# DVE prepares earlier; taps of B and C move to ACT and POOL, bias rows and h_lo to DVE

## The chip, the core and the metric

One core of a Trainium2 chip runs the whole program. The metric is the device time of one execution in microseconds (us). PE is TensorE, DVE is VectorE, ACT is ScalarE, POOL is GpSimd, SP issues most of the DMAs.

## What is computed

Four images of 128 channels and 1024 tokens go through a group norm, a one-head self-attention with a residual, and then a Mamba-2 block with a squeeze-and-excite gate and a second residual. The reference, cut to what matters:

```python
h = group_norm(x, gn_w, gn_b)                                   # 8 groups
q, k, v = split(einsum('bnc,oc->bno', h_flat, qkv_w) + qkv_b, 3)
attn = softmax(einsum('bnc,bmc->bnm', q, k) * C ** -0.5)
x = proj(einsum('bnm,bmc->bnc', attn, v)) + proj_b + x

u = layer_norm(x) * norm_g + norm_b
zxbcdt = einsum('bld,ed->ble', u, in_w)
z, xBC, dt = zxbcdt[..., :128], zxbcdt[..., 128:384], softplus(zxbcdt[..., -4:] + dt_bias)
xBC = silu(causal_depthwise_conv(xBC, conv_w, taps=4) + conv_b)  # xs: 128, B: 64, C: 64 channels
def step(state, inp):                                            # over the 1024 tokens, 4 heads
    state = state * exp(dt_t * A) + (dt_t * x_t) * B_t
    return state, einsum('bhpn,bn->bhp', state, C_t)
y = (scan(step) + Dp * xs) * silu(z)
out = einsum('bld,ed->ble', y * rsqrt(mean(y * y) + EPS) * rms_w, out_w)
x = x + out * sigmoid(se2(relu(se1(mean(out)))))
```

## The kernel before

Every step of the program has a name (`S0a` is the first half row of scores of batch a, `T` the transposes of the probabilities, `PV` their product with the values), and one list, ORDER, says in which order each engine issues its own steps. The attention of one batch is interleaved with the Mamba block of the batch before it, and only the last batch's Mamba block has no attention beside it. The recurrence is done in chunks of 128 tokens by matmuls, with scans on DVE for the decay matrices L and the states. Work comes in halves of 512 tokens, mostly as tiles of 128x512. The convolution of four taps is one scaled copy on ACT and three multiply-adds on DVE for each half of xs (`conv_x`) and of B and C together (`conv_bc`). The engines meet through semaphores only, and PSUM banks are assigned step by step in ORDER (the number behind `@`).

Of the kernel before, what the change touches and what calls it, by code (L numbers as in the profile page):

```python
# [5 lines left out]
F32 = mybir.dt.float32  # L6
# [5 lines left out]
P = 128  # L12
# [47 lines left out]
gn_stats0 gn_mm10 vp_mm gn_dev0 gn_mm20 kq_mm gn_ve0 vp_ev gn_pow0 gn_aff0 win_s h_hi0a xob0a h0a h_hi1a h_lo0a h1a  # L60
kq_ev Q0a h_lo1a V0a@0 q_hi0a gn_bs3 Q1a q_lo0a q_hi1a gn_bs1 S0a v0a V1a@1 q_lo1a v1a gn_bs2 S1a win_mm max0a
gn_stats1 exp0a gn_mm11 exp1a S2a T0a@1 S3a pT0a T1a@1 max1a PV0a pT1a gn_dev1 PV1a exp2a exp3a T2a@1 alog S4a win_ev
pT2a gn_mm21 S5a inv0a res0a T3a@0 max2a PV2a pT3a gn_ve1 PV3a exp4a gn_pow1 exp5a xob0b S6a inv1a gn_aff1 T4a@0
stats0a res1a S7a stats1a pT4a wo_s h0b T5a@1 max3a PV4a pT5a xob1a PV5a exp6a h1b S8a inv2a res2a exp7a T6a@1 S9a
pT6a T7a@0 max4a PV6a pT7a stats2a PV7a exp8a exp9a T8a@0 inv3a res3a S10a pT8a stats3a ln_ve0a T9a@1 S11a ln_pow0a
pT9a PV8a max5a xob1b u_tok0a PV9a xob0c exp10a UT0a@2 inv4a exp11a res4a T10a@1 S12a pT10a S13a T11a@0 max6a PV10a
pT11a PV11a exp12a exp13a S14a inv5a u0a res5a T12a@1 h_hi0b Dt0a@2 pT12a h_lo0b S15a dt_x0a T13a@0 max7a h_hi1b
InX0a@1 h_lo1b stats4a PV12a exp14a pT13a T14a@1 Q0b pT14a sp_exp0a PV13a exp15a q_hi0b Q1b inv6a stats5a raw_x0a sp0a
q_lo0b V0b@1 q_hi1b sp1a sp2a conv_x0a q_lo1b S0b sp3a InZ0a@0 sp4a res6a sp5a S1b sp6a zv0a T15a@0 zt0a max0b PV14a
pT15a conv_x1a PV15a exp0b exp1b conv_x2a T0b@0 S2b sp7a pT0b sp8a inv7a conv_x3a v0b S3b res7a th_x0a T1b@0 max1b  # L70
V1b@1 stats6a InBC0a@1 exp2b stats7a ln_ve1a exp3b S4b ln_pow1a v1b Cum0a@0 raw_bc0a S5b gate0a dA0a pT1b T2b@1 cd0a
# [90 lines left out]
def build(nc, x, x_tok, vecs, qkv_w, proj_wT, proj_b, in_wT, out_wT, se1_wT, se2_wT, out):  # L162
    x_d = x.rearrange("b c h w -> b c (h w)")

    with ExitStack() as ctx:
# [206 lines left out]
        def gated(b, n):  # L372

            return x_all[:, b * TOKENS + n * HALF:b * TOKENS + (n + 1) * HALF].rearrange("p (i c) -> p i c", i=QUAD)

        def wait_h_lo(eng, b, k):

            wait(eng, h_lo0_ready, 0, k if b == 0 else 2)
# [864 lines left out]
```

## Time and profile before

| | us |
|---|---|
| time, median of 2 runs (318.26 to 318.42) | 318.34 |
| the profiled execution, its own time | 318.17 |
| its span in the profile | 316.4 |
| PE busy | 276.6 (87%) |
| DVE busy | 247.8 (78%) |
| ACT busy | 193.2 (61%) |
| POOL busy | 110.5 (35%) |

The granted clock and the busy tenths of the span in 40 slices of 7.9 us:

```profile
PE   0399999999998999899999999999999888689662
...
DVE  4675753686899699669899798898998989988613
...
POOL 6000212204005113610355127153671177447661
PEclk9999999999999999999999999999999999855795
```

A digit is the busy share of a slice in tenths. The span is the profiled execution from its first to its last recorded instruction. Instructions of one engine run in the order of the program, so a busy share of all the span is a mean over stages with different limits. The chain of waits is followed back from the last instruction: each piece is what the one behind it waited for.

### The profile page before, as it was taken

The numbers are of one execution on the slowest core, as the hardware profiler recorded it, in microseconds if no ns is written. First come the engines' busy times: TensorE is split into PE (matmuls) and PEld (weight loads), VectorE is DVE, ScalarE is ACT, GpSimd is POOL, SyncE is SP. The second block draws the span as 40 slices with busy tenths as digits, with TensorE's granted clock in tenths as the row PEclk, the third lists the DMA queues.
The fourth block names the chain that finished last, engine by engine and source line by source line (L and its number), as shares of the span: only waits on it lengthen the run. The fifth ranks groups of instructions, "written<-read, shape, count | busy, mean of one in ns | idle before, by whom it ended". The sixth has DMA issues, their size and how long they took to land.

```text
span 316.4 us, 6092 instructions
## 1 busy us (share of the span) xinstructions
PE 276.6 (87%) x1982; PEld 231.7 (73%) x1982; DVE 247.8 (78%) x541; ACT 193.2 (61%) x379; POOL 110.5 (35%) x125
## 2 busy tenths in 40 slices
PE   0399999999998999899999999999999888689662
PEld 0388888788777987798877797768798865567551
DVE  4675753686899699669899798898998989988613
ACT  1335567779688875885866746747676566551230
POOL 6000212204005113610355127153671177447661
PEclk9999999999999999999999999999999999855795
DMA  6900000000000000000000000000000001000002
GB/s 205 398 10 0 2 0 3 0 2 0 2 1 1 2 2 1 0 2 1 3 2 0 0 2 0 4 35 0 2 0 34 2 3 66 2 1 0 35 1 99
DMA packets 3786, 7.32 MB, mean 23 GB/s; under 512 B 651, under 2 KB 1580, under 8 KB 3756
## 3 DMA queue, kind: packets, MB, share of 16 engines
q1 hardware_dynamic: 3212, 6.72, 5.7%
q8 instruction: 17, 0.28, 0.4%
q10 hardware_dynamic: 544, 0.21, 0.2%
q14 instruction: 13, 0.11, 0.1%
HBM read 4.83 MB, written 2.10 MB: 22 GB/s over the span
## 4 chain that ended last, share of the span: by engine, by line
PE 51%; DVE 23%; issue 13%; POOL 6%; ACT 5%; DVEq 1%; POOLq 0%; ACTq 0%
PE mamba L998 17%; PE scores L998 13%; PE attn_out L998 11%; PE turn L1070 6%; DVE L L932 4%; DVE neg_max L841 3%; DVE pre L881 2%; PE turn L998 2%; ACT probs L571 1%; PE mamba L1088 1%; PE mamba L1135 1%; DVE res L852 1%; POOL y_rstd L514 1%; DVE BC L905 1%; POOL th L505 1%
## 5 line engine op out<-in xcount | busy, mean ns | idle before, releaser
L998 PE MATMUL attn_out<-values,pT 128*128 128x129 f32 x512 | 66.6, 276 | 1.5 <-ACT pT L577 0.6
L998 PEld LDWEIGHTS attn_out<-values,pT 128*128 128x128 f32 x512 | 62.9, 191 | 5.7 <-issue 3.5
L577 ACT ACTIVATE pT<-turn 128x512 f32<-128x512 f32 x64 | 37.8, 595 | 24.0 <-PE turn L1070 23.9
L841 DVE TENSOR_REDUCE neg_max<-scores 128x1 f32<-128x1024 f32 x32 | 39.0, 1218 | 14.5 <-PE scores L998 14.2
L571 ACT ACTIVATE probs<-scores,neg_max 128x512 f32<-128x512 f32 x64 | 42.3, 686 | 10.4 <-DVE neg_max L841 9.9
L932 DVE TENSOR_TENSOR_SCAN L<-mamba,ident 128x512 f32<-128x512 f32 x32 | 38.5, 1213 | 2.3 <-PE mamba L998 2.3
L1070 PE MATMUL turn<-ident,probs 128*128 128x128 f32 x256 | 38.4, 273 | 1.1 <-ACT pT L577 0.9
L1070 PEld LDWEIGHTS turn<-ident,probs 128*128 128x128 f32 x256 | 30.5, 141 | 8.8 <-issue 5.0
L881 DVE SCALAR_TENSOR_TENSOR pre<-raw,vec,pre 128x512 f32<-128x512 f32 x48 | 36.0, 755 | 1.0 <-ACT pre L604 0.8
L998 PE MATMUL scores<-h_hi,q_hi 128*128 128x512 f32 x64 | 29.8, 466 | 1.5 <-ACT probs L571 0.9
L488 POOL TENSOR_TENSOR xend<-xdt,to_end 128x512 f32<-128x512 f32 x8 | 9.6, 1195 | 46.5 <-DVE to_end L939 26.0
L998 PE MATMUL scores<-h_hi,q_lo 128*128 128x512 f32 x64 | 25.5, 399 | 0.0
L998 PE MATMUL scores<-h_lo,q_hi 128*128 128x512 f32 x64 | 25.4, 396 | 0.0
L998 PE MATMUL mamba<-u,winC 128*128 128x512 f32 x48 | 24.8, 602 | 0.2
L481 POOL TENSOR_TENSOR gate<-gate,zv 128x512 f32<-128x512 f32 x16 | 21.1, 1322 | 7.5 <-ACT zv L627 6.5
L505 POOL TENSOR_TENSOR th<-th,sq 128x384 f32<-128x384 f32 (+1 forms) x8 | 9.9, 1231 | 34.0 <-DVE th L961 33.9
L944 DVE TENSOR_TENSOR L<-L,mamba 128x512 f32<-128x512 f32 x32 | 20.7, 676 | 0.0
L470 POOL TENSOR_TENSOR ln_rstd<-ln_var,neg_half 128x4 f32<-128x4 f32 x8 | 8.1, 1013 | 32.2 <-DVE ln_var L863 32.0
L509 POOL TENSOR_TENSOR xs<-y,gate 128x512 f32<-128x512 f32 x8 | 10.2, 1275 | 17.6 <-DVE y L968 17.6
L998 PE MATMUL mamba<-dA_head,pick_chunk 128*128 128x512 f32 x32 | 16.1, 516 | 0.2
L998 PEld LDWEIGHTS scores<-h_hi,q_hi 128*128 128x128 f32 x64 | 12.2, 191 | 4.4 <-issue 2.6
L514 POOL TENSOR_TENSOR y_rstd<-ms,neg_half 128x4 f32<-128x4 f32 x8 | 9.0, 1119 | 15.9 <-DVE ms L971 15.7
(188 smaller groups left out, 589.1 us busy)
## 6 DMA issues: line engine op xcount, KB each, us to landing
res<-in_x_tok SPq DMA_DIRECT2D x4, 512.0 KB, 8.1
out<-res SPq DMA_DIRECT2D x8, 256.0 KB, 2.0
x_all<-in_x SPq DMA_DIRECT2D x3, 512.0 KB, 8.0
x_all<-in_x SPq DMA_DIRECT2D x2, 256.0 KB, 3.1
winT<-in_in_wT SPq DMA_DIRECT2D x1, 194.0 KB, 6.5
wqkv<-in_qkv_w ACTq DMA_DIRECT2D x1, 192.0 KB, 3.7
wpT<-in_proj_wT SPq DMA_DIRECT2D x1, 64.0 KB, 3.6
ob_row<-in_proj_b SPq DMA_DIRECT2D x1, 64.0 KB, 5.6
```

The costliest lines, as they stand in the source:

```text
L481: pool.tensor_tensor(gate[:, half], gate[:, half], zv[:, half], ALU.add if part else ALU.mult).then_inc(gate_ready.sem, 1)
L505: pool.tensor_tensor(yo[:, part], yo[:, part], dx[:, part], ALU.add).then_inc(yo_dx_ready.sem, 1)
L509: pool.tensor_tensor(y2[:, half], y[:, half], gate[:, half], ALU.mult).then_inc(y2_ready.sem, 1)
L514: pool.tensor_tensor(y_rstd[:, four], ms[:, four], neg_half[:, four], ALU.pow).then_inc(y_rstd_ready.sem, 1)
L571: act.activation(probs[:, i % 2, half_of(h)], scores[:, half_of(h)], ACT.Exp, bias=neg_max[:, i:i + 1]).then_inc(exp_done.sem, 1)
L577: act.activation(pT[:, i % 2, QUAD * h:QUAD * (h + 1), :], bank[:, :].rearrange("p (a b) -> p a b", a=QUAD), ACT.Copy).then_inc(pT_ready.s ...
L841: V.tensor_reduce(neg_max[:, n:n + 1], scores[:, :], AX.X, ALU.max, negate=True).then_inc(max_ready.sem, 1)
L881: V.scalar_tensor_tensor(pre[:, k, half_of(n)], raw[:, k, n * HALF + j:(n + 1) * HALF + j], vec[:, at + j:at + j + 1], pre[:, k, half_of(n ...
L932: V.tensor_tensor_scan(L[:, HEADS * n:HEADS * (n + 1), :].rearrange("p a b -> p (a b)"), bank[:, :], ident4[:, :, :].rearrange("p a b -> p ...
L944: V.tensor_tensor(M[:, HEADS * n:HEADS * (n + 1), :], L[:, HEADS * n:HEADS * (n + 1), :], bank[:, tile(c)].unsqueeze(1).broadcast_to([P, H ...
L998: return T.matmul(o, w, v, start=start, stop=stop)
L1070: last = T.transpose(bank[:, tile(c)], probs[:, i % 2, tile(QUAD * h + c)], ident[:, :])
```

## The change

ORDER is a new list. DVE's preparations (copies of the identity, masks) wait for the first constant alone instead of for all of them, and DVE waits for the others behind them. h of the first batch is computed on DVE instead of ACT. The bias row is added to the residual (`xob`) on DVE for all batches, not only the first, and so is `h_lo`. Each of the three further taps of B and C is a scaled copy on ACT (`term`) and an add on POOL; terms go to the free half of `th` or of `x_all`. The last gate product (`g` of the second half of the last batch) runs on DVE, and the last batch's pooled sum reads its four tiles by four matmuls, without the pairwise sum on POOL (`os`). Two new steps of PE, `warm3` and `warm10`, are 3 and 10 matmuls of the identity whose result isn't used.

```diff
-gn_stats0 gn_mm10 vp_mm gn_dev0 gn_mm20 kq_mm gn_ve0 vp_ev gn_pow0 gn_aff0 win_s h_hi0a xob0a h0a h_hi1a h_lo0a h1a
-kq_ev Q0a h_lo1a V0a@0 q_hi0a gn_bs3 Q1a q_lo0a q_hi1a gn_bs1 S0a v0a V1a@1 q_lo1a v1a gn_bs2 S1a win_mm max0a
...
+gn_stats0 vp_mm gn_mm10 gn_dev0 vp_ev gn_mm20 xob0a warm3 kq_mm xob1a gn_ve0 kq_ev gn_pow0 gn_aff0 h0a h_hi0a h1a
+h_hi1a h_lo0a h_lo1a warm10 Q0a win_s Q1a q_hi0a gn_bs3 win_mm q_hi1a q_lo0a q_lo1a V0a@0 gn_bs1 S0a v0a S1a gn_bs2
...
+        def term(b, n, j):
+
+            return th[:, 1, half_of(n)] if j % 2 else x_all[:, b * TOKENS + n * HALF:b * TOKENS + (n + 1) * HALF]
...
         @block.gpsimd
-                elif kind == "xob" and b > 0:
...
-                elif kind == "h_lo" and b > 0:
...
+                elif kind == "conv_bc" and n % TAPS:
+                    n, j = divmod(n, TAPS)
+                    wait(pool, tap0["bc"], b, n + 1)
+                    wait(pool, term_ready, b, PAD * n + j)
+                    wait(pool, tap["bc"], b, PAD * n + j - 1)
+                    pool.tensor_tensor(pre[:, 1, half_of(n)], pre[:, 1, half_of(n)], term(b, n, j), ALU.add
+                                       ).then_inc(tap["bc"].sem, 1)
...
-                elif kind == "g":
+                elif kind == "g" and (b, n) != (BATCH - 1, 1):
...
         @block.scalar
-                elif kind == "h":
+                elif kind == "h" and b > 0:
...
+                elif kind == "term":
+                    n, j = n // PAD, n % PAD + 1
+                    wait(act, raw_ready["bc"], b, n + 1)
+                    wait(act, bc_ready, b - 1, n + 1)
+                    wait(act, tap["bc"], b, PAD * n + j - 2)
+                    act.activation(term(b, n, j), raw[:, 1, n * HALF + j:(n + 1) * HALF + j], ACT.Copy,
+                                   scale=vec[:, CONV_BC + j:CONV_BC + j + 1]).then_inc(term_ready.sem, 1)
...
         @block.vector
-            dve.wait_ge(consts_done.sem, 9 + TERMS)
+            dve.wait_ge(consts_done.sem, 1)
             for h in range(HEADS):
                 V.tensor_copy(ident4[:, h, :], ident[:, :])
...
+            dve.wait_ge(consts_done.sem, 9 + TERMS)
...
-                if kind == "xob" and b == 0:
+                if kind == "xob":
...
-                elif kind == "h_lo" and b == 0:
-                    wait(dve, h_ready, b, n + 1)
+                elif kind == "h" and b == 0:
+                    dve.wait_ge(gn_ready.sem, 1)
+                    V.tensor_scalar(h32[:, half], x_all[:, half], gn_scale[:, 0:1], gn_bias[:, 0:1], ALU.mult, ALU.add
+                                    ).then_inc(h0_ready.sem, 1)
+                elif kind == "h_lo":
+                    wait_h(dve, b, n + 1)
...
-                elif kind in ("conv_x", "conv_bc") and n % TAPS:
+                elif kind == "conv_x" and n % TAPS:
...
+                elif kind == "g" and (b, n) == (BATCH - 1, 1):
+                    wait(dve, gate_ready, b, 2 * n + 2)
+                    wait(dve, y_ready, b, n + 1)
+                    V.tensor_tensor(y2[:, half], y[:, half], gate[:, half], ALU.mult).then_inc(y2_last.sem, 1)
...
         @block.tensor
                 elif kind == "Pl":
-                    wait(pe, o_sum_ready, b, n + 1)
                     bank, done = fill(pe, b, "Pl", n)
-                    mm(bank[:, 0:1], o_sum[:, n, 0, :], ones[:, 0:1], True, False)
-                    mm(bank[:, 0:1], o_sum[:, n, 1, :], ones[:, 0:1], False, True).then_inc(done, 1)
+                    if b < BATCH - 1:
+                        wait(pe, o_sum_ready, b, n + 1)
+                        tiles = [o_sum[:, n, k, :] for k in range(2)]
+                    else:
+                        wait(pe, o_ready, b, n + 1)
+                        tiles = [o_tok[:, QUAD * n + k, :] for k in range(QUAD)]
+                    for k, t in enumerate(tiles):
+                        last = mm(bank[:, 0:1], t, ones[:, 0:1], k == 0, k == len(tiles) - 1)
+                    last.then_inc(done, 1)
```

## Rows read from the trace of the kernel before

**Rows 1.** Busy time of each engine by stretch; last: granted clock, DMA share, GB/s.

```profile
80.00:160.00 80.00, 76.26 (x561) 64.00 (x558) 69.03 (x145) 60.80 (x115) 19.71 (x19) 1.00 0.01 2
...
272.00:288.00 16.00, 12.72 (x51) 9.90 (x50) 13.82 (x24) 7.59 (x20) 8.32 (x9) 0.59 0.01 2
```

**Rows 2.** Chain of waits, 0 to 36 us: start us, duration us, what.

```profile
1.50 0.29 POOL ident L417
...
4.55 1.99 DVE ident L705 x4
...
16.32 1.65 PE scores L998 x3
```

**Rows 3.** Groups by line and shape: busy us, mean ns, idle before and its releaser.

```profile
L881 DVE SCALAR_TENSOR_TENSOR pre<-raw,vec,pre 128x512 f32<-128x512 f32 x48 | 36.0, 755 | 1.0 <-ACT pre L604 0.8
...
L509 POOL TENSOR_TENSOR xs<-y,gate 128x512 f32<-128x512 f32 x8 | 10.2, 1275 | 17.6 <-DVE y L968 17.6
...
L613 ACT ACTIVATE th<-pre 128x512 f32<-128x512 f32 x8 | 5.0, 631 | 0.9 <-DVE pre L881 0.8
```

More of the change, by code:

```diff
@@ new lines @@
+h_hi1a h_lo0a h_lo1a warm10 Q0a win_s Q1a q_hi0a gn_bs3 win_mm q_hi1a q_lo0a q_lo1a V0a@0 gn_bs1 S0a v0a S1a gn_bs2
+V1a@1 max0a gn_stats1 exp0a gn_mm11 v1a S2a exp1a T0a@1 S3a pT0a T1a@0 max1a PV0a pT1a alog gn_dev1 PV1a exp2a exp3a
+xob0b gn_mm21 wo_s S4a gn_ve1 xob1b gn_pow1 T2a@1 inv0a S5a res0a pT2a T3a@0 max2a PV2a pT3a xob0c PV3a exp4a xob1c
+exp5a T4a@1 stats0a S6a inv1a pT4a res1a win_ev S7a T5a@0 max3a PV4a pT5a PV5a exp6a exp7a S8a inv2a res2a stats1a
+gn_aff1 T6a@1 S9a pT6a h0b T7a@0 max4a PV6a pT7a stats2a PV7a exp8a exp9a S10a inv3a res3a stats3a S11a ln_ve0a T8a@0
@@ new lines @@
+ln_pow0a max5a T9a@1 pT8a PV8a exp10a exp11a T10a@0 pT9a S12a u_tok0a PV9a pT10a S13a inv4a res4a T11a@0 max6a UT0a@0
+pT11a PV10a u0a xob0d exp12a InX0a@1 exp13a S14a h1b raw_x0a S15a conv_x0a PV11a max7a h_hi0b T12a@0 conv_x1a h_hi1b
+T13a@1 InBC0a@0 xob1d exp14a exp15a h_lo0b Dt0a@2 pT12a inv5a h_lo1b Q0b raw_bc0a dt_x0a sp_exp0a Q1b pT13a sp0a res5a
+q_hi0b sp1a T14a@0 conv_x2a PV12a term0a sp2a conv_x3a q_hi1b PV13a q_lo0b conv_bc0a q_lo1b S0b term1a conv_bc1a sp3a
+inv6a pT14a S1b res6a stats4a sp4a PV14a conv_bc2a term2a max0b th_x0a T15a@0 sp5a InZ0a@0 conv_bc3a exp0b sp6a
@@ new lines @@
+stats5a xs0a exp1b S2b th_bc0a S3b pT15a zv0a T0b@0 max1b PV15a pT0b sp7a V0b@1 exp2b inv7a stats6a res7a zt0a stats7a
+T1b@0 sp8a exp3b ln_ve1a XsT0a@1 silu0a dA0a S4b ln_pow1a pT1b v0b Cum0a@2 u_tok1a S5b T2b@1 max2b cd0a V1b@0 xdt0a
+UT1a@0 exp4b PV0b exp5b pT2b S6b dec0a u1a S7b h0c InX1a@1 v1b max3b c0a PV1b raw_x1a exp6b T3b@0 inv0b InBC1a@1
+conv_x4a pT3b conv_x5a S8b exp7b res0b Dt1a@0 conv_x6a raw_bc1a dA_rows0a term3a T4b@1 conv_x7a S9b conv_bc4a PV2b
+pT4b max4b conv_bc5a th_x1a T5b@1 term4a dt_x1a T6b@0 xs1a exp8b PV3b conv_bc6a stats0b exp9b BT0a@0 pT5b inv1b gate0a
@@ new lines @@
+S10b term5a S11b sp_exp1a h1c sp9a res1b conv_bc7a sp10a PV4b pT6b max5b T7b@0 th_bc1a DAT0a@1 T8b@1 bt0a silu1a
+exp10b PV5b pT7b S12b pT8b inv2b sp11a sp12a exp11b T9b@0 sp13a sp14a S13b res2b sp15a sp16a PV6b sp17a max6b dA1a
+Cum1a@2 dA_T0a BT1a@0 dec1a cd1a PV7b dA_rows1a bt1a stats1b exp12b L0a@2 pT9b XsT1a@0 l0a S14b exp13b DAT1a@1 inv3b
+T10b@1 xdt1a h_hi0c Dec0a@2 dA_T1a S15b pT10b stats2b decay0a res3b T11b@0 stats3b InZ1a@2 max7b pT11b h_hi1c L1a@0
+h_lo0c Dec1a@1 exp14b PV8b l1a decay1a Q0c exp15b h_lo1c L2a@1 q_hi0c PV9b q_lo0c Q1c inv4b res4b S0c ln_ve0b q_hi1c
@@ new lines @@
+ln_pow0b T12b@1 zt1a q_lo1c T13b@0 stats4b PV10b l2a u_tok0b S1c UT0b@0 max0c PV11b u0b pT12b Dt0b@0 exp0c exp1c
+InX0b@1 dt_x0b pT13b T14b@1 zv1a S2c raw_x0b L3a@0 sp_exp0b pT14b L4a@2 sp0b sp1b S3c c1a inv5b res5b l3a T15b@1 PV12b
+pT15b max1c conv_x0b InBC0b@1 sp2b conv_x1b exp2c PV13b exp3c S4c raw_bc0b inv6b res6b sp3b PV14b conv_bc0b sp4b
+stats5b stats6b S5c l4a PV15b conv_x2b L5a@1 max2c T0c@1 V0c@0 pT0c l5a exp4c L6a@2 T1c@1 v0c inv7b L7a@0 res7b pT1c
+V1c@0 to_end0a l6a G0a@1 v1c stats7b sp5b ln_ve1b exp5c G1a@2 l7a ln_pow1b T2c@0 S6c dx0a to_end1a u_tok1b m0a S7c
@@ new lines @@
+sp6b xend0a m1a term0b PV0c m2a term1b conv_bc1b m3a UT1b@0 m4a PV1c u1b xend1a max3c InX1b@0 conv_bc2b sp7b exp6c
+U0a@1 sp8b m5a dA0b raw_x1b m6a gate1a T3c@1 pT2c st0a S8c term2b Dt1b@0 exp7c conv_bc3b inv0c Cum0b@1 dt_x1b T4c@0
+res0c sp_exp1b conv_x4b conv_x3b S9c m7a dec0b pT3c PV2c max4c cd0b pT4c T5c@1 stc0a InBC1b@0 sp9b conv_x5b dA_rows0b
+PV3c exp8c sp10b raw_bc1b Yo0a@2 inv1c sp11b exp9c DAT0b@1 S10c yo0a conv_bc4b res1c yo_dx0a S11c dA_T0b term3b sp12b
+h0d PV4c conv_x6b th_bc0b max5c T6c@0 pT5c L0b@0 Y0a@2 sp13b exp10c pT6c PV5c y0a term4b silu0b T7c@1 g0a L1b@1 inv2c
@@ new lines @@
+l0b exp11c S12c th_x0b conv_bc5b S13c res2c sq0a pT7c InZ0b@0 max6c conv_bc6b T8c@1 l1b PV6c pT8c term5b PV7c stats0c
+stats1c zv0b conv_bc7b stats2c sp14b L2b@2 exp12c inv3c L3b@1 res3c T9c@0 stats3c l2b S14c exp13c PV8c h_hi0d l3b S15c
+c0b ln_ve0c pT9c Ss0a@2 zt0b ln_pow0c BT0b@1 ms0a h_lo0d gate2a T10c@1 u_tok0c Dec0b@2 max7c PV9c y_pow0a pT10c UT0c@0
+bt0b inv4c to_end0b decay0b sp15b T11c@0 dx1a exp14c Out0a@2 u0c G0b@1 xs0b o0a Q0d m0b h_hi1d XsT0b@2 res4c stats4c
+q_hi0d InBC0c@0 sp16b xdt0b conv_x7b PV10c xend0b raw_bc0c m1b h1d InX0c@2 os0a exp15c h_lo1d gate3a Dt0c@0 raw_x0c
@@ new lines @@
+sp17b pT11c U1a@2 dt_x0c gate0b conv_x0c q_lo0d Q1d sp_exp0c th_bc1b st1a T12c@0 PV11c conv_x1c pT12c dA1b m2b q_hi1d
+Cum1b@0 T13c@1 q_lo1d dec1b stc1a U0b@2 dA_rows1b m3b cd1b S0d inv5c term0c res5c S1d st0b pT13c DAT1b@1 Pl0a@0 max0d
+stc0b T14c@0 Yo1a@2 pl0a conv_bc0c conv_x2c PV12c silu1b exp0d conv_bc1c pT14c dA_T1b PV13c sp0c yo1a T15c@0 stats5c
+Yo0b@0 pT15c BT1b@2 term1c yo0b S2d bt1b conv_x3c conv_bc2c exp1d L4b@2 sp1c Y1a@1 c1b sp2c inv6c res6c yo_dx1a
+stats6c S3d l4b PV14c y1a InZ1b@0 max1d g1a L5b@2 PV15c l5b exp2d gate1b exp3d L6b@1 S4d sp3c term2c l6b S5d zt1b
@@ new lines @@
+conv_bc3c zv1b inv7c sp4c L7b@2 res7c T0d@0 sq1a l7b th_bc0c Ss1a@0 pT0d to_end1b stats7c V0d@1 silu0c ln_ve1c c0c
+BT0c@2 ms1a v0d max2d ln_pow1c G1b@0 bt0c PV0d y_pow1a sp5c exp4d sp6c sp7c sp8c u_tok1c m4b S6d dx0b m5b T1d@1
+yo_dx0b Dec1b@1 m6b pT1d UT1c@2 m7b V1d@0 u1c decay1b Cum0c@2 th_x1b InBC1c@1 cd0c dA0c dec0c InX1c@0 v1d dA_rows0c
+raw_bc1c Out1a@2 raw_x1c exp5d DAT0c@1 T2d@0 xs1b o1a Dt1c@0 dA_T0c S7d term3c dt_x1c os1a Dec0c@1 max3d gate2b Pl1a@0
+decay0c PV1d conv_x4c pl1a exp6d XsT1b@2 conv_x5c T3d@1 pT2d inv0d conv_x6c S8d pT3d res0d conv_bc4c SeA0a@1 conv_x7c
@@ new lines @@
+T4d@1 sp_exp1c PV2d exp7d conv_bc5c sp9c xdt1b hdn0a sp10c PV3d sp11c xend1b SeB0a@1 inv1d sp12c S9d res1d tha0a dx1b
+sp13c term4c U1b@1 sp14c sp15c pT4d gated0a conv_bc6c term5c Y0b@2 sp16c max4d gate3b PV4d sp17c y0b exp8d T5d@0 fin0a
+st1b L0c@2 exp9d S10d l0c stc1b conv_bc7c S11d L1c@1 gated1a pT5d g0b Yo1b@0 l1c InZ0c@2 sq0b yo1b Cum1c@1 zv0c T6d@0
+max5d yo_dx1b dA1c cd1c PV5d dec1c th_bc1c Y1b@0 zt0c inv2d dA_rows1c silu1c pT6d L2c@1 y1b exp10d T7d@1 T8d@0 res2d
+g1b exp11d l2c L3c@2 BT1c@0 PV6d bt1c l3c fin1a InZ1c@0 stats0d gate0c to_end0c DAT1c@1 G0c@2 zt1c sq1b S12d m0c zv1c
@@ new lines @@
+S13d dA_T1c pT7d pT8d stats1d Dec1c@0 max6d th_x0c L4c@1 PV7d decay1c m1c exp12d T9d@0 stats2d T10d@1 th_x1c l4c
+Ss0b@0 pT9d c1c inv3d m2c L5c@1 exp13d S14d res3d pT10d m3c T11d@0 ms0b l5c S15d pT11d T12d@1 stats3d L6c@2 ln_ve0d
+L7c@0 PV8d l6c ln_pow0d PV9d pT12d max7d y_pow0b Out0b@2 gate1c l7c exp14d Ss1b@1 u_tok0d xs0c G1c@0 inv4d to_end1c
+o0b dx0c ms1b res4d XsT0c@1 m4c gate2c exp15d xdt0c UT0d@2 m5c T13d@0 u0d y_pow1b Out1b@1 m6c pT13d os0b m7c Dt0d@2
+o1b xs1c InX0d@0 dt_x0d dx1c XsT1c@1 gate3c raw_x0d InBC0d@2 sp_exp0d sp0d sp1d T14d@1 os1b sp2d raw_bc0d sp3d Pl0b@0
@@ new lines @@
+sp4d xend0c PV10d term0d pl0b xdt1c conv_x0d sp5d PV11d sp6d sp7d conv_bc0d sp8d Pl1b@1 inv5d term1d conv_x1d
+conv_bc1d U0c@2 pT14d res5d pl1b stats4d Cum0d@0 st0c conv_bc2d term2d SeA0b@1 T15d@0 dA0d hdn0b PV12d conv_x2d cd0d
+xend1c stc0c PV13d conv_x3d conv_bc3d dec0d SeB0b@2 pT15d inv6d Yo0c@0 res6d tha0b th_bc0d gated0b U1c@2 yo0c PV14d
+stats5d yo_dx0c st1c Y0c@1 silu0d PV15d y0c dA_rows0d BT0d@2 g0c inv7d stats6d DAT0d@1 res7d InZ0d@0 bt0d stats7d
+stc1c dA_T0d ln_ve1d L0d@1 sq0c Yo1c@2 l0d ln_pow1d zv0d zt0d yo1c L1d@1 th_x0d gated1b L2d@2 yo_dx1c u_tok1d Ss0c@0
@@ new lines @@
+l1d c0d fin0b ms0c l2d UT1d@1 L3d@0 u1d y_pow0c l3d Y1c@2 Dt1d@1 y1c InX1d@2 g1c dt_x1d sp_exp1d sp9d Out0c@1 sp10d
+raw_x1d sp11d sp12d sq1c InBC1d@2 sp13d conv_x4d sp14d xs0d Ss1c@0 raw_bc1d conv_x5d o0c XsT0d@2 sp15d ms1c sp16d
+y_pow1c sp17d to_end0d xdt0d Cum1d@0 dA1d term3d Dec0d@1 conv_x6d xend0d Out1c@2 dec1d cd1d conv_x7d decay0d dx0d
+U0d@0 o1c dA_rows1d os0c InZ1d@1 st0d conv_bc4d DAT1d@2 zv1d dA_T1d conv_bc5d stc0d L4d@0 Pl0c@2 l4d gate0d th_x1d
+term4d pl0c xs1d L5d@0 os1c zt1d L6d@2 l5d conv_bc6d term5d Pl1c@1 pl1c l6d XsT1d@0 gate1d L7d@1 xdt1d SeA0c@2
@@ L129 @@
+conv_bc7d l7d Dec1d@0 hdn0c SeB0c@2 fin1b th_bc1d to_end1d Yo0d@1 tha0c silu1d decay1d dx1d G0d@2 gated0c xend1d
+gated1c gate2d BT1d@0 yo0d m0d yo_dx0d bt1d c1d U1d@0 m1d fin0c m2d m3d G1d@1 fin1c st1d gate3d m4d stc1d Y0d@0 m5d
+Yo1d@2 y0d m6d g0d yo1d m7d yo_dx1d sq0d Y1d@2 Out0d@0 y1d g1d Ss0d@2 sq1d ms0d y_pow0d Ss1d@1 Out1d@2 o0d ms1d
+y_pow1d Pl0d@1 o1d pl0d Pl1d@1 pl1d SeA0d@1 hdn0d SeB0d@1 tha0d gated0d gated1d fin0d fin1d
 """.split()
@@ L310, in build @@
             ("Pl", 2), ("SeA", 1), ("SeB", 1))}
-        xob0_ready, xob_ready = signal("xob0_ready", 2), signal("xob_ready", 2)
-        h_ready, h_hi_ready = signal("h_ready", 2), signal("h_hi_ready", 2)
-        h_lo0_ready, h_lo_ready = signal("h_lo0_ready", 2), signal("h_lo_ready", 2)
+        xob_ready = signal("xob_ready", 2)
+        h0_ready, h_ready, h_hi_ready = signal("h0_ready", 2), signal("h_ready", 2), signal("h_hi_ready", 2)
+        h_lo_ready = signal("h_lo_ready", 2)
         Q_filled, q_hi_ready, q_lo_ready = signal("Q_filled", 2), signal("q_hi_ready", 2), signal("q_lo_ready", 2)
@@ L324, in build @@
         tap = {"x": signal("tap_x", 2 * PAD), "bc": signal("tap_bc", 2 * PAD)}
+        term_ready = signal("term_ready", 2 * PAD)
         th_x_ready, th_bc_ready = signal("th_x_ready", 2), signal("th_bc_ready", 2)
@@ L336, in build @@
         yo_ready, dx_ready, yo_dx_ready = signal("yo_ready", 2), signal("dx_ready", 2), signal("yo_dx_ready", 2)
+        y2_last = signal("y2_last")
         y_ready, y2_ready, sq_ready = signal("y_ready", 2), signal("y2_ready", 2), signal("sq_ready", 2)
@@ L374, in gated, with wait_h, wait_y2 @@
             return x_all[:, b * TOKENS + n * HALF:b * TOKENS + (n + 1) * HALF].rearrange("p (i c) -> p i c", i=QUAD)
+        def term(b, n, j):
+            return th[:, 1, half_of(n)] if j % 2 else x_all[:, b * TOKENS + n * HALF:b * TOKENS + (n + 1) * HALF]
+        def wait_h(eng, b, k):
+            wait(eng, h0_ready, 0, k if b == 0 else 2)
+            if b > 0:
+                wait(eng, h_ready, b - 1, k)
+        def wait_y2(eng, b, n):
+            if (b, n) == (BATCH - 1, 1):
+                wait(eng, y2_last, 0)
+            else:
+                wait(eng, y2_ready, b, n + 1)
         def wait_h_lo(eng, b, k):
-            wait(eng, h_lo0_ready, 0, k if b == 0 else 2)
-            if b > 0:
-                wait(eng, h_lo_ready, b - 1, k)
+            wait(eng, h_lo_ready, b, k)
         block = ctx.enter_context(nc.Block())
@@ L453, in step @@
                                        ).then_inc(gn_rstd_ready.sem, 1)
-                elif kind == "xob" and b > 0:
-                    four = slice(QUAD * n, QUAD * (n + 1))
-                    pool.wait_ge(res_in[b].sem, 16)
-                    pool.wait_ge(vp_ready.sem, 1)
-                    pool.tensor_tensor(res[:, b, four, :], res[:, b, four, :],
-                                       ob_row[:, :].unsqueeze(1).broadcast_to([P, QUAD, P]), ALU.add
-                                       ).then_inc(xob_ready.sem, 1)
-                elif kind == "h_lo" and b > 0:
-                    wait(pool, h_ready, b, n + 1)
-                    wait(pool, h_hi_ready, b, n + 1)
-                    pool.tensor_tensor(h_lo[:, half], h32[:, half], h_hi[:, half].bitcast(F32), ALU.subtract
-                                       ).then_inc(h_lo_ready.sem, 1)
                 elif kind == "ln_pow":
@@ L542, in step @@
                     act.activation(a_exp[:, :], vec[:, ALOG:ALOG + HEADS], ACT.Exp).then_inc(a_exp_ready.sem, 1)
-                elif kind == "h":
-                    act.wait_ge(gn_ready.sem, 1 if b == 0 else 2)
-                    if b > 0:
-                        wait_h_lo(act, b - 1, n + 1)
+                elif kind == "h" and b > 0:
+                    act.wait_ge(gn_ready.sem, 2)
+                    wait_h_lo(act, b - 1, n + 1)
                     wait(act, filled["V"], b - 1, n + 1)
@@ L601, in step @@
                     wait(act, raw_ready[name], b, n + 1)
-                    for used in ((xs_ready,) if kind == "conv_x" else (bc_ready,)):
-                        wait(act, used, b - 1, n + 1)
+                    wait(act, xs_ready if kind == "conv_x" else bc_ready, b - 1, n + 1)
                     act.activation(pre[:, k, half], raw[:, k, half], ACT.Identity, scale=vec[:, at:at + 1],
                                    bias=vec[:, at + TAPS:at + TAPS + 1]).then_inc(tap0[name].sem, 1)
+                elif kind == "term":
[5 more added lines that the diff above has]
+                                   scale=vec[:, CONV_BC + j:CONV_BC + j + 1]).then_inc(term_ready.sem, 1)
                 elif kind == "th_x":
@@ L667, in step @@
                 elif kind == "sq":
-                    wait(act, y2_ready, b, n + 1)
+                    wait_y2(act, b, n)
                     act.activation(sq[:, half], y2[:, half], ACT.Square).then_inc(sq_ready.sem, 1)
@@ L873, in step @@
                                            ).then_inc(dta_ready.sem, 1)
[L874 removed]
+                elif kind == "conv_x" and n % TAPS:
                     n, j = divmod(n, TAPS)
[L876 removed]
                     if j == 1:
[L878 removed]
+                        wait(dve, tap0["x"], b, n + 1)
                     else:
[L880 to L883 removed]
+                        wait(dve, tap["x"], b, PAD * n + j - 1)
+                    V.scalar_tensor_tensor(pre[:, 0, half_of(n)], raw[:, 0, n * HALF + j:(n + 1) * HALF + j],
+                                           vec[:, CONV_X + j:CONV_X + j + 1], pre[:, 0, half_of(n)], ALU.mult, ALU.add
+                                           ).then_inc(tap["x"].sem, 1)
                 elif kind == "sp":
@@ L1048, in step @@
                     pe.wait_ge(vp_ready.sem, 1)
-                    wait(pe, h_ready, b, n + 1)
+                    wait_h(pe, b, n + 1)
                     bank, done = fill(pe, b, "V", n)
@@ L1185, in step @@
                     pe.wait_ge(out_w_ready.sem, 1)
-                    wait(pe, y2_ready, b, n + 1)
+                    wait_y2(pe, b, n)
                     bank, done = fill(pe, b, "Out", n)
```

82 lines of the change are left out of this document (4 added, 78 removed).

## The prediction

> In the long middle the kernel is bound by TensorE: from 80 to 160 us PE is busy 76.26 of 80 us, so at most 3.7 us per 80 us could come back there, while DVE has 69.03 and POOL only 19.71 [rows 1]. Work taken from DVE pays little there. Behind the attention, from 272 to 288 us, DVE is busy 13.82 of 16 us and bounds the tail beside PE's 12.72 [rows 1].
>
> At the start the identity is written on POOL at 1.79 us, but DVE's preparations begin at 4.55 us, behind all of POOL's constants, and the first score matmul at 16.32 us [rows 2]. Letting them begin at 1.8 us takes 2.8 us from the chain of waits; h of the first batch beside h_hi may give some tenths more, the bias rows placed earlier take some back.
>
> The 24 taps of B and C leave DVE, 24 x 0.755 = 18.1 us, and cost ACT about 24 x 0.63 and POOL about 24 x 1.275 us [rows 3]; DVE gets back twelve passes for bias row and h_lo. Of the taps, those of the last batch, 6 x 0.755 = 4.5 us, lie where DVE bounds; with a longer chain through two engines I count 3 us. The last gate product on DVE, at 0.755 us or less instead of 1.275, and no sum on POOL behind it give about 1 us [rows 3]. The sum is 2.8 + 3 + 1 = 6.8 us, to 311.5 us.
>
> The strongest way to slower: each half's three taps take about 3 x 1.275 + 0.63 = 4.5 us through ACT and POOL instead of 2.3 us on DVE, and if PE waits for all eight halves, 17.6 us come on and the 4 us of start and end come off, which gives 332 us.
>
> I predict 311.5 us, 8 times in 10 between 306 and 317; faster by over 2% 0.53, within 2% 0.43, slower by over 2% 0.04.

## The result and the profile after

The change made the kernel about 1% slower.

| kernel | median us (range, runs) | ratio to the kernel before, 95% interval |
|---|---|---|
| before | 317.65 (314.39 to 318.84, 21) | 1 |
| changed | 319.77 (318.17 to 322.22, 22) | 1.0098 [1.0069, 1.0127] |

The ratio on record isn't the quotient of the two medians, which is 1.0067. The profiled execution of the changed kernel took 321.83 us, its span is 320.1 us. From the page: busy time of each engine, and the granted clock in tenths, in 40 slices of 8.0 us.

```profile
PE 281.0 (88%) x2016; PEld 237.3 (74%) x2016; DVE 250.7 (78%) x532; ACT 203.9 (64%) x401; POOL 123.2 (39%) x134
...
PEclk9999999999999999999999999998999769985995
```

The line to look at is DVE's. It lost 24 taps, 24 x 0.755 = 18.1 us, and got twelve passes for bias rows and h_lo, two for h and one gate product, some 15 x 0.69 = 10.4 us at the price of such a pass in the trace before. By that sum it would have come out near 240 us, from 247.8. It came out at 250.7.

Busy time of each engine by stretch (PE, PEld, DVE, ACT, POOL; then granted clock, DMA share, GB/s), which answers to [rows 1]:

```profile
80.00:160.00 80.00, 76.81 (x552) 65.39 (x550) 67.34 (x147) 61.67 (x120) 25.86 (x23) 1.00 0.01 2
...
240.00:256.00 16.00, 13.14 (x90) 11.58 (x90) 13.74 (x27) 10.49 (x22) 11.28 (x11) 0.87 0.01 2
256.00:272.00 16.00, 14.45 (x103) 11.81 (x101) 11.43 (x27) 6.53 (x14) 6.16 (x6) 0.81 0.00 1
272.00:288.00 16.00, 12.89 (x97) 9.71 (x98) 13.39 (x28) 11.51 (x26) 10.91 (x11) 0.94 0.04 17
```

From 80 to 160 us PE is as busy as it was (76.81 us, from 76.26). New is the granted clock of 0.87 and 0.81 from 240 to 272 us, while attention is still running.

The start, as the timeline has it (start us, us, engine, line, operation, tiles, [idle before and its releaser]), which answers to [rows 2]:

```profile
1.83 0.85 DVE L724 COPY ident<-ident 128x128 f32<-128x128 f32 x4 [1.83 <-POOL ident L435]
...
8.60 0.77 PE L1023 MATMUL turn<-wpT,wqkv 128*128 128x128 f32 x2 [8.60 <-DMA ob_row<-in_proj_b]
...
17.11 0.48 PE L1023 MATMUL scores<-h_hi,key_query_hi 128*128 128x512 f32 x1
```

DVE's preparations do begin at 1.83 us, but PE waits until 8.60 us for the landing of the bias row. In the new order the product that needs this row stands ahead of the group norm's matmuls, so the group norm waits as well. The first Q matmul, which writes the tile `scores`, starts at 17.11 us, from 16.32.

Groups by line and shape, which answer to [rows 3] (busy us, mean ns, idle before and its releaser):

```profile
L494 POOL TENSOR_TENSOR pre<-pre,th 128x512 f32<-128x512 f32 x16 | 21.2, 1324 | 41.4 <-ACT pre L615 37.7 <-ACT th L622 2.9 <-issue 0.5
...
L902 DVE SCALAR_TENSOR_TENSOR pre<-raw,vec,pre 128x512 f32<-128x512 f32 x24 | 19.2, 799 | 1.5 <-ACT pre L615 1.4
...
L622 ACT ACTIVATE th<-raw,vec 128x512 f32<-128x512 f32 x16 | 11.6, 726 | 0.8 <-POOL pre L494 0.7
...
L494 POOL TENSOR_TENSOR pre<-pre,x_all 128x512 f32<-128x512 f32 x8 | 10.8, 1356 | 2.7 <-DVE th L982 1.6 <-POOL pre L494 0.5 <-ACT x_all L622 0.4
```

The adds have about the expected size (1.32 and 1.36 us), the copies on ACT took 0.73 us instead of the 0.63 that was counted, and the taps that stay on DVE became longer (799 ns, from 755).

Where DVE's time went is seen in any stretch with both engines at work. The timeline of the changed kernel, 204 to 213.6 us:

```profile
204.28 1.27 POOL L494 TENSOR_TENSOR pre<-pre,th 128x512 f32<-128x512 f32 x1 [2.84 <-ACT pre L615]
204.34 1.24 DVE L751 TENSOR_SCALAR sp_den<-dte 128x16 f32<-128x16 f32 x1 [0.20 <-ACT dte L649]
...
206.25 1.05 POOL L501 TENSOR_TENSOR xend<-xdt,to_end 128x512 f32<-128x512 f32 x1 [0.70 <-DVE xdt L946]
206.37 0.97 DVE L755 TENSOR_TENSOR sp_s<-sp_s,dte 128x16 f32<-128x16 f32 x1
...
207.94 1.29 POOL L494 TENSOR_TENSOR pre<-pre,x_all 128x512 f32<-128x512 f32 x1
208.02 0.34 DVE L874 SCALAR_TENSOR_TENSOR res<-attn_out,inv,res 128x128 f32<-128x128 f32 x1
...
209.19 1.39 POOL L487 TENSOR_TENSOR gate<-gate,zv 128x512 f32<-128x512 f32 x1
...
209.55 1.06 DVE L765 SCALAR_TENSOR_TENSOR sp_log<-sp_sum,sp_s 128x16 f32<-128x16 f32 x1
...
212.71 0.68 DVE L989 TENSOR_TENSOR y<-mamba,th 128x512 f32<-128x512 f32 x1
...
213.53 0.47 PE L1023 MATMUL mamba<-dA_head,pick_chunk 128*128 128x512 f32 x1 [2.46 <-DVE y L989]
```

The softplus chain is the run of short DVE steps (`sp_...`) that compute the softplus of dt. The three of its steps over 16 elements that are shown take 0.97 to 1.24 us, and each ends within 0.04 us of the end of POOL's pass (204.28 + 1.27 = 205.55; 204.34 + 1.24 = 205.58). `res` at 208.02, one of whose inputs lies in PSUM, takes its usual 0.34 us under the same kind of pass. At the end of this stretch PE waits 2.46 us for y, which stands behind the chain.

The same steps in the groups by line and shape, of the kernel before and of the changed one:

```profile
L745 DVE SCALAR_TENSOR_TENSOR sp_log<-sp_sum,sp_s 128x16 f32<-128x16 f32 x8 | 1.8, 222 | 0.1
...
L731 DVE TENSOR_SCALAR sp_den<-dte 128x16 f32<-128x16 f32 x8 | 1.3, 166 | 0.0
```

```profile
L751 DVE TENSOR_SCALAR sp_den<-dte 128x16 f32<-128x16 f32 x8 | 3.5, 435 | 5.0 <-ACT dte L649 5.0
...
L765 DVE SCALAR_TENSOR_TENSOR sp_log<-sp_sum,sp_s 128x16 f32<-128x16 f32 x8 | 3.3, 409 | 0.1
```

Summed over the trace, DVE instructions that overlap a POOL pass take 14.7 us more than the shortest instruction of their own form in the kernel before, and 24.3 us more in the changed one, some 10 us of it under the taps' adds. This sum is called the held time below. Its size depends on what is counted: with every overlap in it, also those of the first copies of the identity, it is 17.5 and 27.2 us. The difference, 9.6 or 9.7 us, hardly does.

### The profile page after: what moved, and what is told of

Its sections match the earlier page's. It is cut to its first block, busy times and chain, and to the rows that moved or that the text cites. A ratio compares the mean times of both kernels' runs of the same rounds, so it can differ in the third digit from the quotient of the medians.

```text
span 320.1 us, 6170 instructions
## 1 busy us (share of the span) xinstructions
PE 281.0 (88%) x2016; PEld 237.3 (74%) x2016; DVE 250.7 (78%) x532; ACT 203.9 (64%) x401; POOL 123.2 (39%) x134
## 4 chain that ended last, share of the span: by engine, by line
PE 51%; DVE 27%; issue 11%; ACT 6%; DMA 2%; POOL 1%; DVEq 1%; SPq 0%; ACTq 0%; POOLq 0%
PE mamba L1023 18%; PE attn_out L1023 12%; PE scores L1023 10%; PE turn L1095 7%; DVE L L953 4%; DVE neg_max L865 2%; DVE L L965 2%; DMA ob_row<-in_proj_b 2%; DVE scanned L973 2%; ACT probs L583 1%; DVE pre L902 1%; PE turn L1023 1%; DVE gn_raw L789 1%; DVE res L874 1%; DVE sp_s L758 1%
## 5 line engine op out<-in xcount | busy, mean ns | idle before, releaser
L1023 PEld LDWEIGHTS attn_out<-values,pT 128*128 128x128 f32 x512 | 65.1, 197 | 7.4 <-issue 4.2
L1023 PE MATMUL attn_out<-values,pT 128*128 128x129 f32 x512 | 69.3, 282 | 1.4 <-DVE res L874 1.0
L494 POOL TENSOR_TENSOR pre<-pre,th 128x512 f32<-128x512 f32 x16 | 21.2, 1324 | 41.4 <-ACT pre L615 37.7
L476 POOL TENSOR_TENSOR ln_rstd<-ln_var,neg_half 128x4 f32<-128x4 f32 x8 | 8.9, 1114 | 68.4 <-DVE ln_var L885 68.4
L902 DVE SCALAR_TENSOR_TENSOR pre<-raw,vec,pre 128x512 f32<-128x512 f32 x24 | 19.2, 799 | 1.5 <-ACT pre L615 1.4
L1023 PEld LDWEIGHTS scores<-h_hi,q_lo 128*128 128x128 f32 x64 | 12.1, 190 | 2.8
L522 POOL TENSOR_TENSOR xs<-y,gate 128x512 f32<-128x512 f32 x7 | 9.3, 1326 | 12.3 <-DVE y L989 12.3
```

The costliest lines, as they stand in the source:

```text
L494: pool.tensor_tensor(pre[:, 1, half_of(n)], pre[:, 1, half_of(n)], term(b, n, j), ALU.add).then_inc(tap["bc"].sem, 1)
L522: pool.tensor_tensor(y2[:, half], y[:, half], gate[:, half], ALU.mult).then_inc(y2_ready.sem, 1)
L902: V.scalar_tensor_tensor(pre[:, 0, half_of(n)], raw[:, 0, n * HALF + j:(n + 1) * HALF + j], vec[:, CONV_X + j:CONV_X + j + 1], pre[:, 0, h ...
L1023: return T.matmul(o, w, v, start=start, stop=stop)
```

## The experiments

All ratios are to the kernel before, run beside on the same chip.

| kernel | median us | ratio, 95% interval |
|---|---|---|
| changed, taps back on DVE | 322.12 | 1.0143 [1.0077, 1.0209] |
| changed, start reordered | 320.86 | 1.0109 [1.0050, 1.0168] |
| changed, in the order before | 320.11 | 1.0103 [1.0036, 1.0170] |
| changed, last attention ahead | 319.01 | 1.0054 [1.0020, 1.0088] |
| changed, last attention and y ahead | 322.70 (320.18 to 325.88) | 1.0171 [1.0065, 1.0276] |
| changed, POOL's adds short | 306.61 | 0.9673 [0.9625, 0.9721] |
| changed, bias rows and h_lo back on POOL | 319.80 | 1.0090 [1.0047, 1.0133] |
| before, with the taps' move alone | 323.86 | 1.0225 [1.0169, 1.0282] |
| before, DVE's taps short | 310.75 | 0.9811 [0.9747, 0.9875] |

**Taps back on DVE.** The lists of POOL and ACT lose the new steps, and DVE has its multiply-adds again:

```diff
-                elif kind == "term":
...
-                elif kind == "conv_x" and n % TAPS:
+                elif kind in ("conv_x", "conv_bc") and n % TAPS:
```

> The changed kernel with the taps of B and C back on DVE as multiply-adds (no scaled copies on ACT, no adds on POOL), in the new order of issue, all else as changed. Theory A (the adds on POOL hold back DVE's instructions, 9.6 us in the trace of the changed kernel, and so the taps bring nothing): those held times go, PE waits less, and the time is 3 us or more below the changed kernel, 314 to 317 us. Theory B (the new order and the start cost it; moving the taps is worth about what was predicted): DVE gets 18.1 us back and loses at most 9.6 us of held time, so it is the changed kernel's time or more, 320 to 325 us.

Measured: 322.12 us. Held time fell to 16.4 us, DVE's busy time rose to 258.3 us, and nothing was gained. PE's wait for y is there without the taps' adds on POOL:

```profile
214.78 0.77 PE L1009 MATMUL mamba<-dA_head,pick_chunk 128*128 128x512 f32 x1 [2.98 <-DVE y L975]
```

In the new order the taps on DVE are no cheaper than on POOL, so theory A fails here. The time lies where theory B put it; that the order alone costs it isn't borne out by the run in the order before, further down. The run also says that all of the change but the taps' move is slower than the kernel before, by 1.4%.

**The start reordered.**

```diff
-gn_stats0 vp_mm gn_mm10 gn_dev0 vp_ev gn_mm20 xob0a warm3 kq_mm xob1a gn_ve0 kq_ev gn_pow0 gn_aff0 h0a h_hi0a h1a
+gn_stats0 gn_mm10 gn_dev0 gn_mm20 vp_mm kq_mm gn_ve0 gn_pow0 gn_aff0 h0a h_hi0a h1a h_hi1a kq_ev warm4 h_lo0a h_lo1a
...
```

> The changed kernel with only the start of the order changed: the group norm's matmuls stand ahead of those that wait for the landing of the bias row, DVE's bias rows stand behind the first scores, and the unused matmuls are 4 x 2 instead of 26. Theory S (the gain of 2.8 us was lost to the landing of the bias row at 8.5 us, which holds the group norm in TensorE's order): the first Q matmul moves from 17.1 us to 11.5 to 13.5 us, and the time falls by 3.5 to 5 us, to 315 to 316.5 us. Rival (the start isn't on the path, since what follows waits for loads or is hidden behind DVE): the time falls by under 1.5 us.

Measured: 320.86 us, no gain. The first Q matmul did start at 12.51 us, 4.6 us earlier. The maximum of the first tile came 2.65 us earlier (19.95, from 22.60), that of the second only 1.48 us earlier (25.32, from 26.80). The stretches of this kernel, with the columns of [rows 1], show one thing that may have taken part of it:

```profile
16.00:24.00 8.00, 5.24 (x30) 4.45 (x29) 5.41 (x11) 2.35 (x4) 0.00 (x0) 0.91 0.04 16
24.00:32.00 8.00, 8.00 (x55) 7.25 (x54) 5.72 (x14) 4.32 (x9) 1.25 (x1) 0.88 0.01 2
```

With four unused matmuls ahead of the scores instead of thirteen, and PE busy for 5.24 of 8 us, the granted clock is 0.91 and then 0.88, where the changed kernel has 1.00 in both. So the rival holds for the end time: this earlier start didn't reach the end. How much of it the lower clock took wasn't run.

**The order before.** The edit replaces ORDER by the old list, with each `term` step right ahead of its `conv_bc` step and without `os0d` and `os1d`.

> The changed kernel's division of work among the engines in the order of the kernel before: the steps stand where they stood, each scaled copy of a tap right ahead of its add, no unused matmuls, no pairwise sum for the last batch. Theory B (the order costs it): below the kernel before by 2 us or more, 312 to 316 us. Theory A (the taps on ACT and POOL cost it, whatever the order): not below the kernel before, 318 to 325 us, with DVE held by POOL's adds for some 8 us as in the changed kernel.

Measured: 320.11 us, as slow as the changed kernel. With the taps on ACT and POOL the new order isn't what makes the change slow; held time is 22.1 us here. Theory A's numbers fit.

**The last attention moved ahead.**

```diff
-sp_exp0d sp0d sp1d T14d@1 os1b sp2d
+sp_exp0d sp0d sp1d T14d@1 T15d@0 pT14d os1b sp2d
...
-PV11d sp6d sp7d conv_bc0d sp8d Pl1b@1 inv5d
+PV11d inv5d res5d pT15d sp6d sp7d PV12d PV13d conv_bc0d sp8d inv6d res6d Pl1b@1
...
```

> The changed kernel with the last transposes and value products of the last batch, and the DVE steps that they need, moved ahead of the softplus chain and the squeeze-and-excite steps in the order. Theory B (in the new order the end of the last attention waits for DVE's softplus chain, it ends at 265 us instead of 255, in a stretch at half the clock): the last residual is written 7 us or more earlier and the time falls by 2.5 to 4 us, to 316 to 317.5 us. Theory A, or any in which the order of the same work about 250 us doesn't matter because all of it must be done before the tail: the time changes by under 1 us.

Measured: 319.01 us. The last residual is written 11.5 us earlier (253.74 us, from 265.24), and the ratio falls by only 0.4% against the changed kernel's, with overlapping intervals. Most of what was moved ahead was only moved.

**That, and y ahead of the softplus chain at 210 us.**

```diff
-sp13c term4c U1b@1 sp14c sp15c pT4d gated0a conv_bc6c term5c Y0b@2 sp16c max4d gate3b PV4d sp17c y0b
+sp13c term4c U1b@1 pT4d gated0a conv_bc6c term5c Y0b@2 y0b max4d sp14c sp15c sp16c sp17c gate3b PV4d
```

> The kernel with the last attention moved ahead (2.4 us below the changed kernel in the traces), and a second change of the order of DVE alone: near 210 us the first half of y of the second batch and the maximum of the last batch's fifth tile stand ahead of the last four steps of the third batch's softplus chain, instead of behind them. Theory B2 (the changed kernel lags since, in the new order, TensorE waits for DVE passes that stand behind the softplus chain, 2.46 us at 211 us for y, with 3.4 us at half the clock behind it, and again at 248 to 253 us): the wait for y falls under 0.8 us, the half clock behind it stays away, and the time falls by 2 to 4 us more, to 315 to 317 us. Rival (such a wait only stores work for later, since DVE's work in all is what binds from 200 us on): under 1 us less, 318 to 319.5 us.

Measured: 322.70 us, a miss. The four runs lie far apart (320.18, 320.60, 324.80 and 325.88 us), so that the size of the loss is uncertain; but none of them was as fast as the slowest run with the last attention alone moved (319.51 us). The timeline of PE in this kernel, its waits after 209 us:

```profile
210.99 0.47 PE L1023 MATMUL mamba<-dA_head,pick_chunk 128*128 128x512 f32 x1 [0.99 <-DVE y L989]
212.84 0.47 PE L1023 MATMUL scores<-h_hi,q_hi 128*128 128x512 f32 x1 [1.39 <-ACT probs L583]
...
215.62 0.47 PE L1023 MATMUL mamba<-dA_head,pick_chunk 128*128 128x512 f32 x1 [1.18 <-DVE scanned L973]
216.68 1.16 PE L1023 MATMUL mamba<-BC,stateT 128*128 128x128 f32 x8 [0.59 <-ACT stateT L683]
```

One wait of 2.46 us became four of 4.15 us in all, and only two of the four are for DVE. The wait for y did fall, to 0.99 us, and the granted clock stayed at 1.00 here, both as theory B2 asked; the time didn't follow. The rival holds: the waits moved and didn't shrink. PE's idle time in the whole profiled execution (320.18 us) is 42.0 us, against 39.1 with the last attention alone moved.

**POOL's adds made short.**

```diff
-                    pool.tensor_tensor(pre[:, 1, half_of(n)], pre[:, 1, half_of(n)], term(b, n, j), ALU.add
+                    some = slice(n * HALF, n * HALF + 32)
+                    pool.tensor_tensor(pre[:, 1, some], pre[:, 1, some], term(b, n, j)[:, 0:32], ALU.add
```

> The changed kernel with the 24 adds on POOL made over 32 of their 512 columns, so that the other columns of the taps are left out; all instructions, waits and the order stay. Theory A2 (the adds' 1.3 us each, in which DVE's short instructions stay held, are what makes DVE late and TensorE wait): held time on DVE falls from 24.3 us by 8 us or more, the wait for y at 211 us from 2.46 us to under 1.2 us, and the time by 3 to 5 us, to 315 to 317 us. Rival (the order alone: the DVE passes stand ahead of y and of the last value products whether or not POOL holds them): the time falls by under 1.5 us.

Measured: 306.61 us, about 13 us below the changed kernel, more than theory A2 asked for. Busy times and granted clock of its page:

```profile
PE 275.6 (90%) x2016; PEld 233.2 (76%) x2016; DVE 240.2 (79%) x532; ACT 203.1 (66%) x401; POOL 98.5 (32%) x134
...
PEclk9999999999999999999999999999999999985796
```

DVE falls by 10.5 us though it has the same instructions; held time is 12.8 us, from 24.3. PE's idle time, span less busy time, falls from 39.1 to 30.4 us, and PE itself is 5.4 us shorter, since the clock stays up until about 270 us. The wait for y is 1.0 us. So cutting the adds on POOL is worth about 13 us. The short adds also hand B and C on earlier and leave POOL free for its other steps (98.5 us busy, from 123.2), which this run doesn't tell from the held time. The 24 scaled copies stayed on ACT at full length.

**Bias rows and h_lo back on POOL.** The edit restores POOL's `xob` and `h_lo` of the later batches as they stand in the kernel before.

> The changed kernel with the bias rows and h_lo of the later batches back on POOL (twelve passes), in the same places of the new order, all else as changed. Theory N1 (the twelve passes of some 0.69 us that DVE got, 8.3 us, are what makes the change slower than the kernel before, since the taps on POOL cost about what they cost on DVE): 2 to 5 us below the changed kernel, 315 to 318 us. Rival N2 (passes on POOL hold DVE about as long as they would take on DVE, whichever they are, so this is an even exchange too, and the loss lies in the new order): within 1.5 us of the changed kernel, 318.5 to 321.5 us.

Measured: 319.80 us, the changed kernel's time to 0.1%. N2 holds in its first half: DVE is 5.7 us less busy (245.0), POOL 14.8 us more (138.0), and nothing comes of it.

**The taps' move alone, in the kernel before.** The edit adds `term`, POOL's `conv_bc` and the smaller DVE branch of the change, and the `term` steps to the old list.

> The kernel before with one part of the change alone: the taps of B and C as scaled copies on ACT and adds on POOL, each copy right ahead of its add in the old order. Theory N1 (the taps are an even exchange, the loss comes from the twelve passes on DVE): within 1.5 us of the kernel before. Rival N3 (the moved taps themselves cost, by DVE's held time and by copies on ACT in front of exp and of the copies of the transposes): slower than the kernel before by 2 to 5 us.

Measured: 323.86 us, 2.25% [1.69, 2.82] or 7.1 us slower. N3 holds, and the loss is larger than the 2 to 5 us that it named. The sums of the stretches, kernel before and then this one:

```profile
sum 316.40, PE 276.56 PEld 231.74 DVE 247.76 ACT 193.21 POOL 110.54; mean PE 69.14 PEld 57.93 DVE 61.94 ACT 48.30 POOL 27.64
```

```profile
sum 322.30, PE 276.62 PEld 231.31 DVE 241.23 ACT 207.01 POOL 140.19; mean PE 69.15 PEld 57.83 DVE 60.31 ACT 51.75 POOL 35.05
```

PE does the same 276.6 us of work, so the whole 5.9 us of span is PE waiting. DVE is 6.5 us less busy, not 18.1, mainly because held time rises from 14.7 to 23.6 us. The waits of PE (in total, times, longest), before and then here:

```profile
PE scores L998 <- ACT probs L571: 0.9, 3, 0.4
PE turn L1070 <- ACT pT L577: 0.9, 2, 0.6
```

```profile
PE scores L1018 <- ACT probs L585: 2.8, 7, 0.7
PE turn L1090 <- ACT pT L591: 2.0, 4, 0.8
...
PE mamba L1018 <- POOL xend L502: 1.5, 2, 1.2
PE mamba L1018 <- ACT C L639: 1.4, 1, 1.4
```

PE waits 3.0 us longer for `probs` and `pT`, which ACT makes and which now share it with 24 scaled copies, and 2.9 us for `xend` and `C`, which it hardly waited for before. None of these four is put down to DVE.

**DVE's taps made short, in the kernel before.**

```diff
+                    width = HALF if name == "x" else 32
+                    some = slice(n * HALF, n * HALF + width)
+                    V.scalar_tensor_tensor(pre[:, k, some], raw[:, k, n * HALF + j:n * HALF + j + width],
```

> The kernel before with the 24 multiply-adds of B and C on DVE made over 32 of 512 columns, so that the rest of those taps is left out; all instructions, waits and the order stay. It prices the taps where they were. Theory N1 (an even exchange: on DVE they cost what their adds cost on POOL, where shortening them gave 13 us): 10 to 15 us below the kernel before. Rival N3 (on DVE they were mostly hidden, and moving them made them dear): under 6 us below the kernel before.

Measured: 310.75 us, 1.9% [1.25, 2.53] or 6.0 us below the kernel before, at the edge of what N3 asked for. That is what the cut is worth where the taps were, and a lower bound for the taps: the short multiply-adds still take DVE 6.2 us (0.259 us each).

## Why the prediction was wrong

The prediction was 311.5 us, 2% faster: 2.8 us from the earlier start, 3 us from the taps of B and C, 1 us from the last gate product. The kernel became 1.0% slower. The main cause is the move of the taps, which was counted as a gain: done alone in the kernel before, with the old order, it made the kernel 7.1 us slower (323.86 us, ratio 1.0225 [1.0169, 1.0282]). Cutting the taps in place, in either kernel, says that they became dearer. On DVE, in the kernel before, multiply-adds over 32 of their 512 columns made it 6.0 us faster (310.75 us); on POOL, in the changed kernel, adds cut in the same way made it about 13 us faster (306.61 us, from 319.77). Both numbers leave out what the cut instructions still take, 6.2 us on DVE and 7.0 us on POOL.

That the loss would go if the taps alone went back to DVE isn't so: with all else as changed that gave 322.12 us, 1.4% slower than the kernel before. In the new order, with the further passes that DVE has there, the taps are no cheaper on DVE than on POOL, so the losses of the parts don't add up to that of the whole.

**"The 24 taps of B and C leave DVE, 24 x 0.755 = 18.1 us."** This is the step that failed, and with it the 3 us that were counted from it. With the taps' move alone, DVE's busy time fell by 6.5 us. Most of the rest came back as held time, which is what DVE's instructions under a POOL pass take beyond the shortest of their form: a 16-element step of the softplus chain took 1.24 us under an add of 1.27 us, and 0.17 us without. The held time rose by 8.9 us in that run, and by 9.6 us in the changed kernel. The Trainium skill, page "SBUF — State Buffer", section "Who interferes with whom", says that a DVE instruction with two SBUF inputs contends with a GpSimd instruction that reads SBUF, over a port pair that the two engines share as an exclusive lock, and that a DVE instruction with at most one SBUF input contends only in a two-port mode. The trace agrees on both sides for the steps with two inputs: those with both in SBUF were held, and `res`, the update of the residual, with one input in PSUM, kept its 0.34 us under an add. `sp_den`, a tensor_scalar with one SBUF input, was held too; in which mode it ran no run here shows. The prediction priced POOL's 1.275 us as POOL's alone.

**"Work taken from DVE pays little" in the middle, where PE is nearly always busy.** That the move would gain little there was right, and the other half was left out: what is put on ACT and POOL can cost there. In the run with the taps' move alone PE's work was the same 276.6 us and its idle time grew by 5.8 us. The waits that grew most are, by 3.0 us, those for exp and the copies of the transposes, both on ACT, by 1.5 us that for POOL's product `xend`, and by 1.4 us that for C, which is made from the taps. The trace puts none of these down to DVE. So that the held time is what makes that kernel late is argued, not shown. That ACT's copies stand in the way of exp is argued too; no run took the copies away alone, and in the changed kernel with POOL's adds cut, the copies stayed and PE waited no longer for exp than in the kernel before (0.9 us).

**The 4.5 us of the last batch's taps, counted as 3 us in the tail.** Not found. In the kernel before, 61.5 us lie between the last residual (254.88 us) and the end; with the taps' move alone it was 62.6 us (259.69 to 322.3). In the whole change this stretch is 6.6 us shorter (54.9 us), but the residual itself comes 10.4 us later, at 265.24 us: work was moved across it. Moving that residual back to 253.74 us by the order brought 0.4%, with overlapping intervals. Moving, besides, DVE's product y ahead of the softplus chain, so that PE's wait for it at 211 us fell from 2.46 to 0.99 us, brought nothing more (322.70 us, 320.18 at best): other waits came up beside it.

**The 2.8 us of the earlier start.** DVE began at 1.83 us as foreseen, but the step from there to the first score failed: in TensorE's new order a product that needs the bias row, which the prediction took no account of, stands ahead of the group norm and waits until 8.60 us. The first matmul that needs the group norm's result, Q's, came 0.8 us later than before. With the group norm put first, it came 4.6 us earlier, and the kernel still took 320.86 us. So the start that was gained in that run didn't reach the end either.

**The last gate product, 1 us.** It lies in the tail and wasn't run alone. The product itself took 0.69 us on DVE, as counted.

**The strongest way to slower** was a longer chain for three taps, through ACT and POOL, with PE waiting for it in all eight halves: 332 us. It named the right place. Of the waits that it asked for, the trace with the taps' move alone shows the 1.4 us for C; the held time of DVE's other instructions it left out.

What remains. The parts beside the taps take something off when the taps are on POOL: the whole change is 1.0% slower, the taps' move alone 2.25%, and the intervals don't touch. With the taps on DVE they cost 1.4%. Bias rows and `h_lo` aren't what helps or hurts as long as the taps are on POOL (back on POOL themselves: 319.80 us), nor is the order as a whole (the changed division in the old order: 320.11 us). With the taps on DVE neither was run by itself, so it stays open whether the new order or DVE's twelve further passes make the taps dear there. The early preparations, h on DVE and the last gate product were not separated. Left open too is how the 13 us divide into held time, the later arrival of B and C, and POOL's other steps; 5.4 us of the 14.1 us by which the two traces differ are PE's own busy time, at a higher granted clock.

## What to carry to other kernels

An elementwise pass moved from DVE to POOL isn't wholly off DVE. Look in the trace whether a 16-element step of DVE grows to the length of the POOL pass that it falls under; here 18.1 us of passes were moved and DVE was 6.5 us less busy. Price a group of instructions in place by cutting it to a few columns, on either engine, before arguing what its move is worth; here that gave 6 us against 13. A price found in one order needn't hold in another: the taps on DVE were cheap in the old order and dear in the new one. When waits of PE move about as the order is changed and the time stays, as they did here when y was moved ahead, suspect the amount of work rather than its order.

## What the runs showed of the hardware

A wait of PE can cost again through the clock. In the changed kernel the wait of 2.46 us for y is followed by score matmuls at first of 0.40 and then of 0.63 us. The timeline of PE, and the stretches before and behind (each line: from and to, length, busy time of PE, PEld, DVE, ACT and POOL, then granted clock, DMA share, GB/s):

```profile
213.53 0.47 PE L1023 MATMUL mamba<-dA_head,pick_chunk 128*128 128x512 f32 x1 [2.46 <-DVE y L989]
...
214.07 0.40 PE L1023 MATMUL scores<-h_lo,q_hi 128*128 128x512 f32 x1
...
215.04 0.63 PE L1023 MATMUL scores<-h_lo,q_hi 128*128 128x512 f32 x1
```

```profile
211.00:214.40 3.40, 0.94 (x5) 0.78 (x5) 3.40 (x6) 1.27 (x2) 2.90 (x3) 1.00 0.20 77
214.50:217.50 3.00, 3.00 (x11) 2.50 (x11) 2.58 (x4) 2.15 (x3) 0.74 (x1) 0.50 0.00 0
```

The granted clock is 1.00 up to 214.4 us and 0.50 behind it, the lower of its two levels, 1.2 GHz; before it fell, PE was busy for 0.94 of 3.4 us. In five of the kernels this wait is 2.46 to 2.98 us, and in each the clock falls within 1.3 us of its end; in the two where it is 1.0 us (y moved ahead; POOL's adds cut) the clock stays at 1.00 there. With y moved ahead the time didn't drop for it (320.18 us at best). At the start it is alike: with thirteen unused matmuls (26 records in the trace) ahead of the first scores the granted clock of 16 to 32 us is 1.00; with four of them, and PE idle for a third of 16 to 24 us, it is 0.91 and 0.88.
